# Causal attention: diagonal maxima jobs of several heads side by side in one PSUM bank

## What was changed

For each tile of 128 queries, the jobs off the diagonal are now listed first, chunk by chunk over the four heads, and then those on the diagonal. A diagonal job of 128 columns takes four heads, one of 256 columns two, side by side in the 512 columns of a bank; those of 384 and 512 columns keep one head. TensorE signals after the last matmul of the job, VectorE after the last reduction.

```diff
--- before.py
+++ after.py
@@ -644,13 +644,17 @@
     last_unit = {g: max(u for u in range(U) if units[u][0] == g) for g in range(QG)}
 
     if windows:
-        jobs = [(g, j, t, 0, 2 * KW) for g in range(QG) for t in range(g * TG, (g + 1) * TG, 2) for j in range(HG)]
+        jobs = [(g, j, t, 0, 2 * KW, 1) for g in range(QG) for t in range(g * TG, (g + 1) * TG, 2) for j in range(HG)]
     else:
-        jobs = [(t // TG, j, t, c, min(GW, (t + 1) * P - c * GW))
-                for t in range(QT) for j in range(HG) for c in range(t // TG + 1)]
+        jobs = []
+        for t in range(QT):
+            g, own = t // TG, (t % TG + 1) * P
+            heads = min(HG, 1 << (GW // own).bit_length() - 1)
+            jobs += [(g, j, t, c, GW, 1) for c in range(g) for j in range(HG)]
+            jobs += [(g, j, t, g, own, heads) for j in range(0, HG, heads)]
 
     weight = [sum(GW - x[3] for x in units[:u + 1]) for u in range(U)]
-    cols = [sum(x[4] for x in jobs[:i + 1]) for i in range(len(jobs))]
+    cols = [sum(x[4] * x[5] for x in jobs[:i + 1]) for i in range(len(jobs))]
     unit_of = [min(u for u in range(U) if cols[i] * weight[-1] <= weight[u] * cols[-1] + 1) for i in range(len(jobs))]
     jobs_at = [[i for i in range(len(jobs)) if unit_of[i] == u] for u in range(U)]
     group_jobs = [sum(1 for x in jobs if x[0] <= g) for g in range(QG)]
@@ -913,7 +917,7 @@
                     n_pv += 1
 
                 def maxima(k, i):
-                    g, j, t, c, n = jobs[i]
+                    g, j, t, c, n, heads = jobs[i]
                     buf = k % BUFS
                     if i == 0 and not k:
                         pe.wait_ge(pads_set, 4)
@@ -921,14 +925,15 @@
                         pe.wait_ge(qk_in[buf], 16 * ROW_LOADS * arrivals(k))
                     wait_bank(pe, k, "job", i)
                     bank = bank_of(k, "job", i)
-                    q_tile = lambda t: QA[0:ROWS, buf, j, PAD + t * P:PAD + (t + 1) * P]
+                    q_tile = lambda t, j=j: QA[0:ROWS, buf, j, PAD + t * P:PAD + (t + 1) * P]
                     if windows:
                         for x in range(2):
                             last = pe.matmul(bank[:, x * KW:(x + 1) * KW], q_tile(t + x),
                                              KA[0:ROWS, buf, j, (t + x) * P:(t + x) * P + KW], start=True, stop=True)
                     else:
-                        last = pe.matmul(bank[:, 0:n], q_tile(t), KA[0:ROWS, buf, j, PAD + c * GW:PAD + c * GW + n],
-                                         start=True, stop=True)
+                        for h in range(heads):
+                            last = pe.matmul(bank[:, h * n:(h + 1) * n], q_tile(t, j + h),
+                                             KA[0:ROWS, buf, j + h, PAD + c * GW:PAD + c * GW + n], start=True, stop=True)
                     last.then_inc(m_done, 1)
 
                 for k, what, x in order:
@@ -1016,8 +1021,10 @@
 
                                 if n_job >= 2:
                                     dve.wait_ge(m_free, n_job - 1)
-                                ins = dve.tensor_tensor_reduce(junk[:, n_job % 2, 0:n], bank[:, 0:n], mask_q[:, GW - n:GW], 1.0,
-                                                               LOWEST, ALU.add, ALU.max, part[:, j, t, c:c + 1])
+                                for h in range(heads):
+                                    ins = dve.tensor_tensor_reduce(
+                                        junk[:, n_job % 2, h * n:(h + 1) * n], bank[:, h * n:(h + 1) * n],
+                                        mask_q[:, GW - n:GW], 1.0, LOWEST, ALU.add, ALU.max, part[:, j + h, t, c:c + 1])
                             else:
                                 ins = dve.tensor_reduce(part[:, j, t, c:c + 1], bank[:, 0:n], AX, ALU.max)
                             ins.then_inc(m_free, 1)
```

## What the kernel has to compute

```python
x = x + attn_a(layernorm(x)); x = x + ffn(layernorm(x))
# causal attention, pos added to q and k:
scores = einsum('bhqd,bhkd->bhqk', q, k) * 256 ** -0.5
scores = where(k > q, -max_float, scores)
out = einsum('bhqk,bhkd->bhqd', softmax(scores), v) @ Wo
x = x + out; x = x + ffn(layernorm(x))
```

## Where the time went without the edit

| what | before |
|---|---|
| median of 3 runs (lowest to highest) | 2919.23 us (2914.11 to 2920.70) |
| profiled execution, its time and its span | 2912.53 us, 2910.8 us |
| matmuls (PE) busy in the span | 2624.4 us, 90% |
| VectorE (DVE) busy | 2140.2 us, 74% |
| ScalarE (ACT) busy | 1712.7 us, 59% |
| GpSimd (POOL) busy | 488.4 us, 17% |

### Its profile

The page is one execution under the profiler, slowest core; times in us unless marked ns, Lnnn a source line. Parts: engine busy times, 40 slices in busy tenths (PEclk is TensorE's granted clock), DMA queues, the critical chain, the costliest instruction groups (busy, mean ns, idle before and its releaser), DMA issues. The chain is left out here.

```text
span 2910.8 us, 61149 instructions
## 1 busy us (share of the span) xinstructions
PE 2624.4 (90%) x22340; PEld 1358.2 (47%) x22404; DVE 2140.2 (74%) x6715; ACT 1712.7 (59%) x2375; POOL 488.4 (17%) x1075
## 2 busy tenths in 40 slices
PE   6957777767999599999999999999999999999788
PEld 5845555556998433333333333333333333333278
DVE  5657677655665598888887888888888888888156
ACT  6943444443666336666666666666666666666533
POOL 4641111114554300000000000000000000000043
PEclk9978898888999779999999999999999999999899
DMA  7778888857764731122022022022022022000284
GB/s 237 255 228 179 188 190 184 182 122 225 233 198 152 202 73 38 25 61 56 8 61 57 7 61 58 6 61 58 6 61 62 15 48 61 14 7 10 67 255 147
DMA packets 289476, 302.81 MB, mean 104 GB/s; under 512 B 133268, under 2 KB 243128, under 8 KB 289144
## 3 DMA queue, kind: packets, MB, share of 16 engines
q1 hardware_dynamic: 289176, 298.90, 40.1%
HBM read 193.16 MB, written 105.66 MB: 103 GB/s over the span
## 5 line engine op out<-in xcount | busy, mean ns | idle before, releaser
L959 ACT ACTIVATE causal_probs<-causal_s_bank 128x1024 f32<-128x1024 f32 (+3 forms) x1280 | 1095.8, 894 | 499.2 <-PE causal_s_bank L881 345.2
L1022 DVE TENSOR_REDUCE causal_part<-causal_m_bank 128x1 f32<-128x512 f32 x1536 | 1010.1, 685 | 187.6 <-PE causal_m_bank L930 178.8
L930 PE MATMUL causal_m_bank<-causal_KA,causal_QA 96*128 96x512 bf16 (+3 forms) x2560 | 802.8, 357 | 49.3 <-DMA causal_KA<-k_parts 24.8
L881 PE MATMUL causal_s_bank<-causal_QA,causal_KA 99*128 99x512 bf16 (+3 forms) x2560 | 707.2, 348 | 3.6 <-DMA causal_QA<-low_maxima 1.5
L910 PE MATMUL causal_o_bank<-causal_probs,causal_V 128*17 128x512 f32 (+3 forms) x5120 | 591.9, 534 | 0.4 <-ACT causal_probs L959 0.4
L930 PEld LDWEIGHTS causal_m_bank<-causal_KA,causal_QA 96*128 96x128 bf16 x2560 | 211.9, 97 | 724.2 <-DVE causal_part L1022 338.8
L1019 DVE CUSTOM_DVE_ANT_0 causal_junk<-causal_m_bank,causal_mask_q 128x128 bf16<-128x128 f32 (+3 forms) x1024 | 484.2, 483 | 81.9 <-PE causal_m_bank L930 81.8
L1011 DVE CUSTOM_DVE_ANT_0 window_junk<-window_m_bank,window_mask_q 128x192 bf16<-128x192 f32 x1024 | 294.3, 353 | 107.9 <-PE window_m_bank L927 104.3
L881 PEld LDWEIGHTS causal_s_bank<-causal_QA,causal_KA 99*128 99x128 bf16 x2560 | 240.7, 98 | 187.3 <-ACT causal_probs L959 20.9
L1052 POOL TENSOR_SCALAR causal_neg<-causal_top 128x16 f32<-128x16 f32 x64 | 16.2, 253 | 1613.1 <-DVE causal_top L1029 1613.1
L959 ACT ACTIVATE window_probs<-window_s_bank 128x1024 f32<-128x1024 f32 x128 | 130.6, 1023 | 172.8 <-PE window_s_bank L876 172.8
(11 more groups left out here) (159 smaller groups left out, 2847.1 us busy)
## 6 DMA issues: line engine op xcount, KB each, us to landing
window_QA<-q_parts SPq DMA_DIRECT2D x96, 256.0 KB, 5.4
window_KA<-k_parts SPq DMA_DIRECT2D x96, 256.0 KB, 5.3
causal_QA<-q_parts SPq DMA_DIRECT2D x96, 256.0 KB, 5.2
causal_KA<-k_parts SPq DMA_DIRECT2D x96, 256.0 KB, 5.7
window_V<-values SPq DMA_DIRECT2D x32, 544.0 KB, 7.5
q_parts<-first_parts SPq DMA_DIRECT2D x32, 384.0 KB, 2.9
k_parts<-first_parts SPq DMA_DIRECT2D x32, 384.0 KB, 2.9
q_parts<-middle_parts SPq DMA_DIRECT2D x32, 384.0 KB, 2.8
```

The source lines that it names most:

```text
L881: last = pe.matmul(bank[:, off:GW], KA[0:ROWS + PARTS, buf, j, PAD + kb * P:PAD + (kb + 1) * P], QA[0:ROWS + PARTS, buf, j, PAD + g * GW + ...
L930: last = pe.matmul(bank[:, 0:n], q_tile(t), KA[0:ROWS, buf, j, PAD + c * GW:PAD + c * GW + n], start=True, stop=True)
L959: act.activation(probs[:, n_pv % 2, 2 * half:2 * half + 2, off:GW], s_bank[:, n_half % 2, :, off:GW], ACT.Exp, scale=score_scale).then_inc ...
L1022: ins = dve.tensor_reduce(part[:, j, t, c:c + 1], bank[:, 0:n], AX, ALU.max)
```

## On the chip

Run time went down by 1.4%.

The kernel with the change took 2875.80 us (median of 4 runs, 2872.23 to 2879.87) against 2918.40 us before: a ratio of 0.9856, 95% interval 0.9837 to 0.9875, so 42.6 us or 1.4% faster. The other stages differ by a few us from run to run. In the two profiled executions the first causal matmul started at 1006.6 us and the last at 2738.6 us before, at 1010.3 and 2702.3 us after: 40.0 us less, while the whole spans (2910.8 and 2878.1 us) differ by 32.7 us.

The account below looks back on a forecast made before the run. The prediction took TensorE to pace the causal stage, with nothing gained on VectorE. Of 55 us of true delay, 23 us was masked and half of that merged, so 12 us less: 2907 us, within 2886 to 2926 us.

Parts of the forecast that it names:

- TensorE sets the pace and no work is removed: Causal stage, 1600 to 1900 us: TensorE's matmuls cover 296.15 of 300 us, VectorE 248.59; no column, matmul or reduction goes.
- About a tenth of the listed waiting truly delays TensorE: Weight loads for maxima behind reductions: of 230.5 plus 162.2 us waiting, some 39 us delays TensorE, 55 us over the stage.
- The merged jobs own a fifth of it: Causal stage's masked part, 162.2/392.7 of 55 us, is 23 us; half the masked jobs merge, giving 11 to 12 us.
- A few us may come or go with the new order: Causal stage: full chunks of all heads now precede the diagonal ones, which could add or remove a few us.
- The way to slower: Causal steps: VectorE waits for the last of four matmuls, the bank for four reductions; 22 us more, to 2941 us.

## Looking back

### Why the prediction was right in direction and far too small

What happened: four 128-column jobs, or two of 256 columns, now take one turn of the three-bank ring instead of four or two, and TensorE, which paces the causal stage, no longer stops for VectorE where short jobs come in a clump. The lost time, counted ahead of every maxima matmul as the interval from start to start less the usual one, fell from 3.91 to 1.19 us per step, by 2.72 us. Over 16 steps that would be 43.5 us; the causal stage became 40.0 us shorter in the profiled executions, and the kernel 42.6 us faster (2918.40 to 2875.80). With the order and places of the new kernel kept and only the bank taken per head again, the time was 2936.78 us; with the banks shared and the old list it was 2870.93 us.

- *TensorE sets the pace and no work is removed.* Right. Reductions lasted as long after as before (684 and 685 ns for a full one), and in all seven kernels measured the step less the lost time was 102.3 to 102.6 us.
- *About a tenth of the listed waiting truly delays TensorE, 39 us in 1200 us.* About right, with luck, since no row gave the tenth: counted from matmul to matmul it was 3.91 us in a step of 106.3 us, 44 us in 1200 us.
- *The merged jobs own a fifth of it: the masked reductions' share of the waits, 41%, then half of that because half of the masked jobs are merged; 11 to 12 us over the stage.* This is the step that failed. The jobs that are merged, those of 128 and 256 columns, themselves lost 2.42 us per step, 62% of the whole 3.91, and 2.36 us of that went. Both factors were too small: all masked jobs together lost 2.64 us, 67% instead of 41%, and nearly all of that, not half, lay at the short ones. The named releaser is no price list: it tells which reduction freed the bank, not what filled the ring. At the start of a step the third short matmul waited for the full-width last job of the step ahead, while short jobs held the two other banks. The full chunks lost 1.28 us, and 0.60 us of that went too, while the 384-column jobs lost 0.23 us more. The cause of these two smaller shifts stays open: the full chunks lost 0.67 us with a bank per head at the new places and 0.90 us with banks shared and the old list, the 384-column jobs 0.25 and 0.02 us.
- *A few us may come or go with the new order.* Right: the new list without sharing took 2922.55 us, 0.2% above the kernel before, and sharing without the new list was as fast as with it (2870.93 us).
- *The way to slower: a shared bank is handed over only as a whole, in coarser steps, which could add 22 us.* It cost little. VectorE's idle time ahead of masked 128- and 256-column jobs rose from 7.6 to 31.6 us over the stage, but it isn't the pacer, and TensorE lost only 0.06 us per step at these jobs. The Trainium skill's page "PSUM — Partial Sum Buffer", section "PSUM bank collisions raise a hardware error", asks for the handover by bank and quadrant and not by address. The kernel keeps to that, as the four heads' results go over together; no run here shows a collision, and a finer handover was not tried.

Nor was the gain that of fewer synchronisations: with 20 turns per step merged but all the old signals and VectorE's old waits put back, the kernel took 2872.30 us. And the gain doesn't add up job by job: with only the 128-column jobs shared, which is 12 of the 20 turns, about 17 us came (2897.64 against 2914.57 us), because the stop at the start of a step moved from the tile with 128 columns (1.17 to 0.00 us per step) to the next, with 256 (0.01 to 1.13 us). What the change would gain from the 256-column jobs alone, or a ring of more than three banks with one job in each, was not tried.

### What to carry to other kernels

Measure a ring of buffers in turns, not in columns: where short jobs come in a clump, put several into one buffer, and price the change by the stops between successive instructions of the pacing engine at that place, not by the share of waits that names the short jobs' reductions. Clear a whole clump, or the stop may move to the next job in line, as it did here with only the 128-column jobs shared (17 us gained instead of 42.6). The Trainium skill's page "Perfetto Trace Analysis", section "Matmuls", advises that independent matmul groups rotate through different banks so that reading one out overlaps the next. This kernel rotates before and after the change; with three banks and the same places, a bank for each short group took 2936.78 us and packed banks 2875.80 us, so here the measurement decides for packing the bank first and rotating then.

### What the runs showed of the hardware

At a granted clock of 1.00, the 2.4 GHz level, four matmuls of 128 columns with a new weight load each took 0.22 us from the first start to the start of the next instruction (1517.48 to 1517.70 us in the trace of the change), 55 ns each, although every weight load's own row lasts 95 to 98 ns: a load's row starts with the matmul ahead of it and is still running when its own matmul starts. VectorE's masked reductions of 128 columns start every 0.21 us although their rows add up to 0.28 plus 0.08 us. Another 320 signals from TensorE and 320 from VectorE, with VectorE's waits that go with them, cost nothing that can be measured (2872.30 against 2875.80 us).
